# One tile of 128 edges as the unit of the first graph layer, in place of two

**Profiler page.** The page is one execution under the profiler, slowest core; times in us unless marked ns, Lnnn a source line. Parts: engine busy times, 40 slices in busy tenths (PEclk is TensorE's granted clock), DMA queues, the critical chain, the costliest instruction groups (busy, mean ns, idle before and its releaser), DMA issues. The chain is left out here.

```text
span 3257.2 us, 51141 instructions
## 1 busy us (share of the span) xinstructions
PE 2189.7 (67%) x13091; PEld 1849.9 (57%) x13092; DVE 1780.9 (55%) x4102; ACT 1332.3 (41%) x2969; POOL 1589.4 (49%) x1585
## 2 busy tenths in 40 slices
PE   2999985777777777777626085350430079999998
PEld 1888874656666556565426074230430069999997
DVE  4111125777777777776675434426663365656564
ACT  0444444655565655555301053130111344444443
POOL 1056217777777777777250534327227223334333
PEclk8999986888888888888755588685555589999999
DMA  6355447777765555556542244222302632222221
GB/s 141 126 208 213 193 172 210 214 209 211 208 194 144 145 145 145 144 144 132 53 123 72 78 158 144 68 74 51 97 31 104 210 77 42 46 48 47 48 47 26
DMA packets 225887, 402.34 MB, mean 124 GB/s; under 512 B 58684, under 2 KB 153543, under 8 KB 219086
## 3 DMA queue, kind: packets, MB, share of 16 engines
q0 software_dynamic: 84864, 206.63, 26.2%
q1 hardware_dynamic: 122002, 187.73, 17.3%
q10 hardware_dynamic: 18892, 6.45, 0.9%
HBM read 247.26 MB, written 155.68 MB: 124 GB/s over the span
## 5 line engine op out<-in xcount | busy, mean ns | idle before, releaser
L720 POOL DMA_INDIRECT sum_ring<-h_tab,gnn_edge_row x880 | 839.4, 954 | 268.0 <-issue 260.7
L981 PE MATMUL sum_bank<-sum_ring,sum_one_hot 128*128 128x264 f32 x1760 | 583.0, 494 | 215.2 <-issue 195.7
L981 PEld LDWEIGHTS sum_bank<-sum_ring,sum_one_hot 128*128 128x128 f32 x1760 | 418.7, 247 | 334.5 <-issue 227.0
L1802 POOL DMA_INDIRECT out_dram<-moe_y,moe_to_node x112 | 185.9, 1659 | 383.9 <-ACT moe_y L1828 353.0
L643 PE MATMUL rows_bank<-rows_w_rows,rows_xnT 128*128 128x264 f32 x1568 | 358.6, 387 | 1.7 <-ACT rows_xnT L265 1.7
L643 PEld LDWEIGHTS rows_bank<-rows_w_rows,rows_xnT 128*128 128x128 f32 x1568 | 295.1, 191 | 50.3 <-ACT rows_xnT L265 2.1
L770 ACT ACTIVATE sum_distance_by_lane<-all_iota,gnn_minus_local 128x128 bf16<-128x128 f32 x880 | 267.3, 386 | 0.1
L836 DVE TENSOR_TENSOR sum_ring<-sum_ring,sum_bank 128x1024 f32<-128x1024 f32 x220 | 265.7, 1209 | 0.5 <-ACT sum_ring L784 0.4
L970 PEld LDWEIGHTS sum_bank<-gnn_dst_half,sum_one_hot_T 128*128 128x128 f32 x1760 | 226.2, 205 | 43.9 <-issue 40.3
L970 PE MATMUL sum_bank<-gnn_dst_half,sum_one_hot_T 128*128 x1760 | 230.9, 289 | 28.7 <-ACT sum_one_hot_T L763 14.3
L1960 PE MATMUL moe_bank<-moe_w_low,moe_hidden_high 128*128 x896 | 244.2, 273 | 0.0
(11 more groups left out here) (406 smaller groups left out, 4151.3 us busy)
## 6 DMA issues: line engine op xcount, KB each, us to landing
h_tab<-rows_h_rows SPq DMA_DIRECT2D x49, 1056.0 KB, 3.9
sum_local_rows<-local_tab SPq DMA_DIRECT2D x110, 256.0 KB, 3.8
sorted<-sum_blank_row SPq DMA_DIRECT2D x49, 387.0 KB
moe_stage<-in_L_ffn_W_dram SPq DMA_DIRECT2D x16, 1024.0 KB
moe_tile<-sorted POOLq DMA_DIRECT2D x58, 258.0 KB, 4.1
sum_ring<-h_tab,gnn_edge_row POOLq DMA_INDIRECT x880
sorted<-sum_zero SPq DMA_DIRECT2D x49, 256.0 KB
mask_tab<-rows_masks POOLq DMA_DIRECT2D x7, 1560.0 KB, 7.9
```

The lines of the kernel that those rows point to most:

```text
L720: nc.gpsimd.indirect_dma_start(ring[:, t % (RING * ST), :], None, k.h_tab, bass.IndirectOffsetOnAxis(k.edge_row[:, t:t + 1], 0)).then_inc( ...
L981: last = nc.tensor.matmul(sum_b[j][:, 0:W0], hot[:, m % 2, t, :], ring[:, m % RING * ST + t, :], start=(u == 0), stop=(u == G - 1))
L1802: nc.gpsimd.indirect_dma_start(a["out"], bass.IndirectOffsetOnAxis(to_node[:, n % 2, h:h + 1], 0), y[:, n % 2, h, :], None, bounds_check=N ...
```

**Old kernel.**

| what | value |
|---|---|
| median of 3 executions | 3266.43 us (3259.31 to 3270.81) |
| the profiled execution | 3259.22 us |
| its span | 3257.2 us |
| mean granted TensorE clock | 0.803 |
| PE busy | 2189.7 us (67%) |
| DVE busy | 1780.9 us (55%) |
| ACT busy | 1332.3 us (41%) |
| POOL busy | 1589.4 us (49%) |
| first and last gather of `attend0` (L720) issued at | 471.4 and 1577.2 us |

**Task.**

```python
N, E, R, H, D = 6250, 100000, 8, 8, 32      # nodes, edges, relations, heads, width of a head
x = x + gnn0(layernorm(x), W, attn_src, attn_dst, (src, dst), edge_type)   # the layer that is changed
x = x + ffn0(layernorm(x)); x = x + gnn1(layernorm(x)); x = x + ffn1(layernorm(x))

def gnn0(x, W, attn_src, attn_dst, edge_index, edge_type):
    h_all = einsum('nf,rof->rno', x, W).reshape(R, N, H, D)
    h_src, h_dst = h_all[edge_type, src], h_all[edge_type, dst]
    scores = einsum('ehd,hd->eh', h_src, attn_src) + einsum('ehd,hd->eh', h_dst, attn_dst)
    scores = where(scores > 0, scores, 0.2 * scores)
    amax = maximum(segment_max(scores, dst), 0.0)
    w = exp(scores - amax[dst])
    w = w / (segment_sum(w, dst) + 1e-12)[dst]
    return segment_sum(h_src * w[..., None], dst).reshape(N, H * D)
```

**Modification.** The edges of a block are padded to a multiple of 128 in place of 256. The layer then has room for 830 tiles in 104 steps of 8 tiles (26 windows), where it had 880 tiles in 110 steps (28 windows). Every tile is summed into a bank by itself and added to the accumulator by itself: 8 sums and 8 adds a step, over the same four banks. A step reads two packed words of block numbers in place of one. In the picked scores the relation is now the innermost index, so that the reduction over the relations reads neighbouring words. In `relation_rows` the tables have 7 columns of 128 lanes in place of 4 of 256, and the masks are built in rounds of 2 windows in place of 4.

```diff
-G = 2
-GE = G * P
-GROUPS0 = (E + NT * (GE - 1)) // GE + 1
-SG = 4
-STEPS0 = -(-GROUPS0 // SG)
-ST = SG * G
+HALF = 2
+GE = HALF * P
+TILES0 = (E + NT * (P - 1)) // P + 1
+SG, ST = 4, 8
+STEPS0 = -(-TILES0 // ST)
 WK = P // H0
-WS0 = WK // SG
+WT = WK * HALF
+WS0 = WT // ST
...
-        MC0 = 4
+        MC0 = 2
...
+        def blocks_of(eng, n):
+            return [b for j in range(ST // SG) for b in unpacked(nc, eng, k.blocks[0:1, n * ST // SG + j:n * ST // SG + j + 1], BITS, SG, NT - 1)]
...
             def reduce(n):
                 v.wait_ge(kept_ok, n + 1)
-                nc.vector.reduce_sum(part[:, :, :], kept[:, :, :].rearrange("p t (r h) -> p t h r", r=R), AX.X).then_inc(part_ok, 1)
+                nc.vector.reduce_sum(part[:, :, :], kept[:, :, :].rearrange("p t (h r) -> p t h r", r=R), AX.X).then_inc(part_ok, 1)
...
-                new = unpacked(nc, DVE, k.blocks[0:1, m:m + 1], BITS, SG, NT - 1) if adding else None
+                new = blocks_of(DVE, m) if adding else None
...
                 if late:
-                    add(m * SG - 2, old[2])
+                    for j in (4, 5):
+                        add((m - 1) * ST + j, old[j])
...
                 if late:
-                    add(m * SG - 1, old[3])
+                    for j in (6, 7):
+                        add((m - 1) * ST + j, old[j])
...
                 if adding:
-                    add(m * SG, new[0])
+                    for j in (0, 1):
+                        add(m * ST + j, new[j])
...
                 if adding:
-                    add(m * SG + 1, new[1])
+                    for j in (2, 3):
+                        add(m * ST + j, new[j])
...
             def total(m, j):
-                g = m * SG + j
+                g = m * ST + j
                 pe.wait_ge(hot_ok, m + 1)
-                pe.wait_ge(msg_ok, m * 2 + j // 2 + 1)
+                pe.wait_ge(msg_ok, m * 2 + j // SG + 1)
                 if g >= SG:
                     pe.wait_ge(added, g - SG + 1)
-                for u in range(G):
-                    t = j * G + u
-                    last = nc.tensor.matmul(sum_b[j][:, 0:W0], hot[:, m % 2, t, :], ring[:, m % RING * ST + t, :], start=(u == 0), stop=(u == G - 1))
-                last.then_inc(summed, 1)
+                nc.tensor.matmul(sum_b[j % SG][:, 0:W0], hot[:, m % 2, j, :], ring[:, m % RING * ST + j, :], start=True, stop=True).then_inc(summed, 1)
```

More of the change, by code:

```diff
@@ L26 @@
 W0 = D + H0
-G = 2
-GE = G * P
-GROUPS0 = (E + NT * (GE - 1)) // GE + 1
-SG = 4
-STEPS0 = -(-GROUPS0 // SG)
-ST = SG * G
+HALF = 2
[3 more added lines that the diff above has]
+STEPS0 = -(-TILES0 // ST)
 WK = P // H0
-WS0 = WK // SG
+WT = WK * HALF
+WS0 = WT // ST
 WIN0 = -(-STEPS0 // WS0)
 STEPS = WIN0 * WS0
-GT = WIN0 * WK
+GT = WIN0 * WT
 GC = -(-(GT + 1) // P)
+SR = ST // HALF
 RING = 8
@@ L46 @@
 assert BITS ** SG <= 1 << 24 and NT <= BITS
-assert STEPS % RING == 0 and WS0 == 4 and GROUPS0 <= STEPS0 * SG <= GT and GC * P >= GT
+assert STEPS % RING == 0 and WS0 == 4 and TILES0 <= STEPS0 * ST <= GT and GC * P >= GT and GC <= HALF * SG
 class Chain:
@@ L317, in relation_rows @@
         blk, blk_row, packed = s.sb("block_of_group", [P, GC]), s.sb("block_row", [1, GC * P]), s.sb("packed", [1, GT // SG])
[L318 to L321, removed]
+        g_row, g_dst = s.sb("group_rows", [P, GC, P], I32), s.sb("group_dst", [P, GC, P], I32)
+        valid = s.sb("valid", [P, GC, P])
+        node, local16 = s.sb("node", [P, GC, P]), s.sb("local16", [P, GC, P], BF16)
+        turned = s.sb("to_turn", [P, 3, GC, P])
         type_i = g_dst
-        MC0 = 4
+        MC0 = 2
+        assert WIN0 % MC0 == 0
         seen, mask = s.sb("node_rows", [P, MC0, GE]), s.sb("masks", [P, MC0, 3, MW])
@@ L426, in _ @@
                         sp.wait_ge(node_ok, 1)
[L427 removed]
+                        sp.dma_start(k.node_tab[1:, :].rearrange("r (j e) -> (r j) e", j=HALF).rearrange("(c p) e -> p c e", p=P), node[:, :, :]).then_inc(node_st, 16)
                         sp.dma_start(k.local_tab.rearrange("(c p) e -> p c e", p=P), local16[:, :, :]).then_inc(node_st, 16)
@@ L430, in _ @@
                         sp.wait_ge(node_st, 48)
-                        nt = k.node_tab[1:1 + GT, :].rearrange("(w g) e -> w g e", g=WK)
+                        nt = k.node_tab[1:1 + GT // HALF, :].rearrange("(w g) e -> w g e", g=WK)
                         sp.dma_start(fst[:, :], nt[:, :, 0]).then_inc(ends_in, 16)
                         sp.dma_start(lst[:, :], nt[:, :, GE - 1]).then_inc(ends_in, 16)
-                        sp.dma_start(prv[:, :], k.node_tab[0:GT, :].rearrange("(w g) e -> w g e", g=WK)[:, :, GE - 1]).then_inc(ends_in, 16)
+                        sp.dma_start(prv[:, :], k.node_tab[0:GT // HALF, :].rearrange("(w g) e -> w g e", g=WK)[:, :, GE - 1]).then_inc(ends_in, 16)
                     if t == 34:
@@ L455, in _ @@
                 nc.scalar.activation(wx[:, c, :, D:W0], got_v[:, c, :, 0, :], ACT.Copy).then_inc(v_ok, 1)
-                nc.scalar.activation(wd[:, c, :].rearrange("p (r h) -> p r h", r=R), got_v[:, c, :, 1, :], ACT.Copy).then_inc(v_ok, 1)
+                nc.scalar.activation(wd[:, c, :].rearrange("p (h r) -> p r h", r=R), got_v[:, c, :, 1, :], ACT.Copy).then_inc(v_ok, 1)
             norm.root(act)
@@ L506, in _ @@
             ch.link(nc.vector.tensor_tensor(need[:, :], cut[:, 1:2], cut[:, 0:1], ALU.subtract))
-            ch.link(nc.vector.tensor_scalar(need[:, :], need[:, :], float(GE - 1), None, ALU.add))
+            ch.link(nc.vector.tensor_scalar(need[:, :], need[:, :], float(P - 1), None, ALU.add))
             ch.link(nc.vector.tensor_copy(need_i[:, :], need[:, :]))
-            ch.link(nc.vector.tensor_scalar(need_i[:, :], need_i[:, :], GE.bit_length() - 1, None, ALU.arith_shift_right))
+            ch.link(nc.vector.tensor_scalar(need_i[:, :], need_i[:, :], P.bit_length() - 1, None, ALU.arith_shift_right))
             ch.link(nc.vector.tensor_copy(need[:, :], need_i[:, :]))
@@ L513, in _ @@
             ch.link(nc.vector.tensor_copy(bl[:, 0:1], bank[7][0:NT, 0:1]))
-            ch.link(nc.vector.scalar_tensor_tensor(bl[:, 1:2], bl[:, 0:1], float(-GE), cut[:, 0:1], ALU.mult, ALU.add))
+            ch.link(nc.vector.scalar_tensor_tensor(bl[:, 1:2], bl[:, 0:1], float(-P), cut[:, 0:1], ALU.mult, ALU.add))
             ch.link(nc.vector.tensor_copy(bl[:, 2:3], cut[:, 1:2]))
@@ L527, in _ @@
                                                            accum_out=got[:, j, c:c + 1]))
-            ch.link(nc.vector.scalar_tensor_tensor(got[:, 1, :], grp[:, :], float(GE), got[:, 1, :], ALU.mult, ALU.add))
+            ch.link(nc.vector.scalar_tensor_tensor(got[:, 1, :], grp[:, :], float(P), got[:, 1, :], ALU.mult, ALU.add))
             ch.link(nc.vector.tensor_scalar(got[:, 1, :], got[:, 1, :], float(E), None, ALU.min))
@@ L547, in turn0 @@
                 for c in range(GC):
-                    nc.vector.tensor_scalar(valid[:, c, :], lane[:, :], got[:, 2, c:c + 1], None, ALU.is_lt)
+                    nc.vector.tensor_scalar(valid[:, c, :], lane[:, 0:P], got[:, 2, c:c + 1], None, ALU.is_lt)
                 ch.link(nc.vector.tensor_copy(turned[:, 0, :, :], g_row[:, :, :]))
@@ L569, in keep @@
                 to = (k.edge_row, k.minus_local, k.type_f)[n]
-                v.wait_ge(turn_ps, n * G + j + 1)
-                nc.vector.tensor_scalar(to[:, :].rearrange("p (g j) -> p g j", j=G)[:, :, j], bank[7][:, 0:GT], -1.0 if n == 1 else 1.0, None, ALU.mult).then_inc(turn_free, 1)
+                v.wait_ge(turn_ps, n * HALF + j + 1)
+                part = to[:, j * SG * P:min((j + 1) * SG * P, GT)]
+                nc.vector.tensor_scalar(part, bank[7][:, 0:part.shape[1]], -1.0 if n == 1 else 1.0, None, ALU.mult).then_inc(turn_free, 1)
             def turn5():
@@ L603, in _ @@
                     turns_at[t]()
-                if TURN0 <= t < TURN0 + 3 * G:
-                    keep(*divmod(t - TURN0, G))
+                if TURN0 <= t < TURN0 + 3 * HALF:
+                    keep(*divmod(t - TURN0, HALF))
         @block.tensor
@@ L656, in _ @@
                 product(t, t % 2)
-                if TURN0 <= t < TURN0 + 3 * G:
-                    n, j = divmod(t - TURN0, G)
+                if TURN0 <= t < TURN0 + 3 * HALF:
+                    n, j = divmod(t - TURN0, HALF)
                     pe.wait_ge(turn_ok, 1)
                     if n + j:
-                        pe.wait_ge(turn_free, n * G + j)
-                    for c in range(GC):
-                        last = nc.tensor.transpose(bank[7][:, c * P:(c + 1) * P], turned[:, n, c, j * P:(j + 1) * P], k.ident[:, :])
+                        pe.wait_ge(turn_free, n * HALF + j)
+                    for c in range(j * SG, min((j + 1) * SG, GC)):
+                        last = nc.tensor.transpose(bank[7][:, c % SG * P:(c % SG + 1) * P], turned[:, n, c, :], k.ident[:, :])
                     last.then_inc(turn_ps, 1)
@@ L679, in attend0 @@
```

(51 more changed lines are left out.)

4 lines of the change are left out of this document (2 added, 2 removed).

**Predicted.** GpSimd's gathers (10.04 us a step) give way to VectorE: 7.81 + 3.16 - 0.40 = 10.57 us, plus 0.3 us, is 10.87 us; x 104 = 1130 us against 1104 us, 26 us more. Predicted 3292 us, range 3250 to 3325 us.

**After the run.** Slower: a run takes 1.4% more time than it did.

The changed kernel takes 3309.23 us (median of 4 executions, 3304.3 to 3324.96) against 3266.74 us: 1.014 times the time before, 95% interval 1.012 to 1.016, 42.5 us more. The profiled execution took 3305.89 us, with a span of 3304.2 us and a mean granted TensorE clock of 0.797.

A forecast was written before the change was run, and what follows sets the result against it.

The forecast's parts named there:

- Direction and main term: First graph layer: slower, as four more VectorE adds a step, 4 x 0.79 = 3.16 us, outweigh fewer steps; chance 0.65.
- the 0.36 us: VectorE's adds: idle time between two adds, the second waiting for the first, beside 0.43 us of work.
- The hand-over of banks: Between TensorE and VectorE: eight hand-overs over four banks cost the time; posed with the follow-up runs, no chance given.
- The reduction: VectorE's reduction over the relations: neighbouring words bring 1069 ns to about 0.67 us, 0.40 us less a step.
- The allowance of 0.3 us a step: VectorE's step: an estimate for reading the second packed word and for TensorE's late sums ahead of each window's score transpose.
- The terms left out: Table building, longer by a few links early on, and its masks: counted as nothing; no term for the stage's ends.
- a few links: Table building ahead of the stage: somewhat longer early on, counted as nothing.

**Why the prediction was right, and where it was not.**

**Direction and main term, right.** The prediction said that the change moves the pace of the first graph layer from GpSimd's gathers (10.04 us for the 8 gathers of a step) to VectorE, whose four more adds a step, 0.79 us each, outweigh what 104 steps save against 110. It forecast 3292 us, 26 us more; measured were 3309.2 us, 42.5 us more. In the trace VectorE's wait for gathers fell from 200.4 to 25.7 us in 900 us, GpSimd's wait for freed slots rose from 5.5 to 80.8 us, and a step takes 11.05 us where 10.87 us were forecast. From the first to the last score the stage grew by 25.2 us, near the 26 us forecast, and part of that is luck. The steps of the kernel before were forecast too cheap as well: its last five stood 13.4 us apart, as its gathers landed late there, which makes some 17 us more than 10.04 us a step. VectorE-paced, the changed kernel does not show this; its own steps were 0.18 us longer than forecast, some 19 us. The two misses nearly cancel.

**The main cause.** Each of the eight adds takes its block number from a register, and the arithmetic for its column's address stood between the add's wait for the add before it and the add itself. Behind another add this left VectorE idle for 0.36 us. With that arithmetic moved ahead of the waits, and every add, wait and word kept, the kernel took 3213.5 us, 0.982 times the time before in place of 1.014, and a pair of adds took 0.97 us in place of 1.22 us, its starts 0.53 us apart in place of 0.79 us. The adds' own work, 4 x 0.43 = 1.72 us a step more, fits: VectorE then still waited 34.1 us for gathers in 800 us of the full stage. So the four more adds a step do not by themselves make the kernel slower; they did so together with the gap. With two tiles summed into one bank and four adds a step, which takes away adds and gaps (and adds some tiles to a wrong block), the kernel took 3214.6 us, no less. With three of the adds moved away from their neighbours, which parts two of the four pairs, it took 3235.5 us.

**What the gap was put down to, wrong.** The prediction read the 0.36 us as the time that an add needs to wait for the one before it. The size held, since the pairs of the changed kernel are 0.79 us apart. The mechanism did not: with one word of block numbers used for all eight tiles (tiles 4 to 7 then go to other tiles' blocks), the adds of tiles 4 to 7 kept their waits and stood 0.54 us apart, their addresses being in registers already. The wait accounts for less: an instruction that does not wait for the add ahead of it starts 0.35 us behind that add's start (1003.47 against 1003.12 us in the changed kernel), one that waits 0.53 us, and one with the arithmetic behind its wait 0.79 us. That is 0.18 us for the wait and 0.26 us for the arithmetic. The Trainium skill, page "VectorE: DVE Perf Modes", section "The DRAIN you can't avoid", states that a semaphore behind each of eight copies costs nothing over one behind the last. These runs agree only in that the wait alone is not the 0.36 us; the 0.18 us measured here for a wait are not nothing, and the measurement decides. The Trainium skill, page "Perfetto Trace Analysis", section "Sequencer Loop", has engine instructions pushed into a queue, where they wait for their semaphores, while control instructions are started by the sequencer itself. The traces agree with that order: where the gap was, the register instructions began only behind the wait for the add before (1002.80 us, then 1002.87, 1002.94 and 1003.02 us), and where it was not, none stood there.

**The hand-over of banks, a rival, nothing.** Four banks now serve eight tiles. With TensorE handing over four banks a step and VectorE still adding eight times (each bank twice) the kernel took 3322.3 us and 11.09 us a step, not less than with eight hand-overs.

**The reduction, right.** Forecast were 0.67 us for 1.07 us; it takes 0.674 us. With the old layout put back alone the kernel took 3348.0 us, 38.8 us more, against 395 ns x 104 = 41 us. The Trainium skill, page "Vector Engine (DVE) Microarchitecture Reference", section "Measured stream behaviour on trn2", states that a port streams at full rate only in runs of at least two neighbouring 4-byte words that start on an 8-byte boundary. The trace agrees in direction: 2.09 ns a word at a distance of eight words, 1.32 ns at neighbouring ones.

**The allowance of 0.3 us a step, near.** The second word shows as 0.34 us a step of idle time ahead of the relation, 0.06 us before, and the score transposes, which now stand behind the last sums of a step, as 0.20 us of waiting a step, 0.05 us before. That is 0.43 us.

**The terms left out.** The prediction multiplied a step by the number of steps and counted nothing for the ends. The stage started 4.9 us later, as VectorE looks up seven columns of tiles in place of four ahead of TensorE's first product; the prediction had named them as a few links and given them nothing. The last five steps, which have no scoring and so take no time from gathers to hide work in, took 13.1 us more: 20 more adds at 0.79 us are 15.8 us, an upper bound. Together these 18 us are about the 17 us between forecast and measurement.

**What to carry to other kernels.**

Where an engine's instruction takes its address from a register, look at what stands between its wait and itself. A wait holds up the register arithmetic behind it, and that arithmetic then runs in the open; put it ahead of the wait, behind a long instruction. An idle stretch of one constant length that the profile puts down now to one engine and now to another was the instruction stream here (0.36 us), so read the instructions between the wait and the work before changing dependencies. When a change moves work onto an engine with slack, multiply by the steps, but price the fill and the drain of the pipeline apart, since the slack is not there.

**What the runs showed of the hardware.**

- Two adds of 128 x 264 words, the second waiting for the first through a semaphore, take 0.96 to 0.97 us on VectorE, 0.53 us from start to start, when their addresses are ready, and 1.22 us, 0.79 us apart, when two register operations and an address computation stand behind the wait. An instruction that does not wait for the add ahead of it starts 0.35 us behind that add's start.
- Loading a packed word into a register takes VectorE's sequencer 0.31 us. A second one in a step costs VectorE some 0.3 us of idle time (27.8 us against 5.1 us in 900 us with one word), which does not show in the time where GpSimd sets the pace (34.0 us in the kernel of 3213.5 us).
- GpSimd issues an indirect gather of 128 rows every 1.25 us (0.95 us and 0.30 us of issue), and one gather took as long (955 against 953 ns) with VectorE more loaded. With 8 gathers a step this is the floor, 10.04 us, for the kernel with four adds (10.19 us a step) and the one with early addresses (10.22 us a step), in both of which VectorE waits for gathers.
- The last gathers of a stage can land slower than they are issued: the last five steps of the kernel before were 13.4 us apart, with a gather still issued every 1.25 us.
